# Gate and up products of one token group moved from the shared stage into the routing stage of a mixture-of-experts kernel

## The edit

The gate and up products of tokens 0 to 511 are computed by the experts' stage, between the pieces of the routing. The tokens are loaded and transposed there, the 11 weight chunks are loaded and split into high parts (ScalarE) and low parts (GpSimd), and each product of silu(gate) and up goes to a DRAM tensor `held` of 1408 x 512. The loops over the 16 placing rounds are unrolled and run in chunks 6 to 9, two rounds after the gate products and two after the up products. The shared stage runs 7 groups as before (tokens 512 on) and then one that loads `held`, splits it and makes the down products alone. The diff, cut to its core:

```diff
+    GT, SI = held.shape[1], sw_gate.shape[1] // P
...
+    FIRST = 6
+    def rounds_after(t, part):
+        at = 2 * (2 * (t - FIRST) + part)
+        return range(at, at + 2) if 0 <= at < ROUNDS else range(0)
...
 @block.sync (experts)
+        sp.dma_start(a_rows[:], attn[0:GT, :].rearrange("(s p) h -> p s h", p=P)).then_inc(a_rows_in, 16)
+        load_up(0)
+        load_up(1)
         load(0)
         sp.wait_ge(consts, 8)
         for j in range(FEWEST, NTILES):
             sp.dma_start(routed[...], zeros[:]).then_inc(filled, 16)
+        for t in range(SI):
+            if t + 2 < SI:
+                sp.wait_ge(a_wlo, t + 1)
+                load_up(t + 2)
+            sp.wait_ge(a_h_done, t + 1)
+            sp.dma_start(held[t * P:(t + 1) * P, :], a_h[t % 2][:]).then_inc(a_stored[t % 2], 16)
...
 @block.gpsimd
-        rounds(pool, times_token)
+        def up_low(t):
+            pool.wait_ge(a_whi, t + 1)
+            if t >= 2:
+                pool.wait_ge(a_u_mm, t - 1)
+            pool.tensor_tensor(a_lo[t % 2], a_raw[t % 2][:], a_hi[t % 2], ALU.subtract).then_inc(a_wlo, 1)
+        for t in range(FIRST + 1):
+            up_low(t)
+        for t in range(FIRST, SI):
+            for m in rounds_after(t, 0):
+                times_token(m, m % 2)
+            if t + 1 < SI:
+                up_low(t + 1)
+            for m in rounds_after(t, 1):
+                times_token(m, m % 2)
...
 @block.scalar
+        up_high(0)
+        up_high(1)
+        for t in range(SI):
+            act.wait_ge(a_g_mm, t + 1)
+            if t >= 2:
+                act.wait_ge(a_h_done, t - 1)
+            act.activation(a_silu[t % 2][:], a_ps_g[t % 2], ACT.Silu).then_inc(a_silu_done, 1)
+            if t + 2 < SI:
+                up_high(t + 2)
+            if t == SI - 3:
+                split(0, 0)
-        split(0, 0)
+        act.wait_ge(a_u_mm, SI)
         x_high(0)
...
 @block.vector
+        def up_h(t):
+            dve.wait_ge(a_silu_done, t + 1)
+            dve.wait_ge(a_u_mm, t + 1)
+            if t >= 2:
+                dve.wait_ge(a_stored[t % 2], 16 * (t // 2))
+            dve.tensor_tensor(a_h[t % 2][:], a_silu[t % 2][:], a_ps_u[t % 2], ALU.mult).then_inc(a_h_done, 1)
...
+        (up_h(0) to up_h(4) stand between the steps of the routing: after the first of the two maxima,
+         before the ranks, after the scan, after the bounds, after the first slots)
-        rounds(dve, hot_ones)
-        dve.wait_ge(id_mm, TOPK * NBLK)
-        dve.tensor_copy(token_of[:], ps_id).then_inc(ids_done, 1)
+        for t in range(FIRST, SI):
+            for m in rounds_after(t, 0):
+                hot_ones(m, m % 2)
+            up_h(t - 1)
+            for m in rounds_after(t, 1):
+                hot_ones(m, m % 2)
+            if t == FIRST + 3:
+                dve.wait_ge(id_mm, TOPK * NBLK)
+                dve.tensor_copy(token_of[:], ps_id).then_inc(ids_done, 1)
+        split(0, 0)
+        up_h(SI - 1)
...
 @block.tensor
+        for m in range(HT):
+            up_turn(m)
+        pe.wait_ge(a_xlo, HT)
+        for t in range(SI):
+            pe.wait_ge(a_wlo, t + 1)
+            if t >= 2:
+                pe.wait_ge(a_silu_done, t - 1)
+            up(t, 0, a_ps_g[t % 2], a_g_mm)
+            if t == FIRST:
+                pe.wait_ge(copied, 2)
+            for m in rounds_after(t, 0):
+                place_tokens(m, m % 2)
+            if t >= 2:
+                pe.wait_ge(a_h_done, t - 1)
+            up(t, 1, a_ps_u[t % 2], a_u_mm)
+            if t == 1:
+                rank()
+            for m in rounds_after(t, 1):
+                place_tokens(m, m % 2)
...
 shared
+    HELD = 1
-    NG = NTOK // GT
+    NG = NTOK // GT - HELD
...
 @block.sync (shared)
         groups(sp, group)
-        store(NG - 1)
+        for t in range(NI):
+            load_held(t)
+            if 0 <= t - 2 < GB:
+                store_block(NG - 1, t - 2)
+                load_residual(NG, t - 2)
+        store(NG)
...
 @block.vector (shared)
+        def group_held():
+            for t in range(NI):
+                n = NI * NG + t
+                dve.wait_ge(h_in[t % 2], 16 * (t // 2 + 1))
+                dve.wait_ge(y_mm, n if t == 0 else n - 1)
+                dve.tensor_copy(h_hi[t % 2][:], h_up[t % 2][:]).then_inc(hhi_done, 1)
+                dve.wait_ge(hhi_done, n + 1)
+                dve.tensor_tensor(h_lo[t % 2][:], h_up[t % 2][:], h_hi[t % 2][:], ALU.subtract).then_inc(h_split, 1)
+                if t < GB:
+                    add_chosen(NG - 1, t)
+            add_down(NG)
...
 @block.tensor (shared)
         groups(pe, group)
+        for t in range(NI):
+            down(NG, t)
```

More of the change, by code:

```diff
@@ L584, in _, with experts @@
         run_units(pe, step, -4, 5)
-def experts(nc, ctx, sems, keep, attn, w_gate, w_up, w_down, routed):
+def experts(nc, ctx, sems, keep, attn, w_gate, w_up, w_down, sw_gate, sw_up, held, routed):
     import concourse.bass as bass
@@ L651, in experts @@
     ps_y = [bank(f"ps_y{n}", [P, H]) for n in range(SB)]
+    GT, SI = held.shape[1], sw_gate.shape[1] // P
+    a_rows, a_raw = keep["ahead"]["rows"], keep["ahead"]["raw_gu"]
+    a_x_hi, a_x_lo = sb("a_x_hi", [P, HT, GT], f32r), sb("a_x_lo", [P, HT, GT], f32r)
+    a_silu, a_h = [sb(f"a_silu{n}", [P, GT], f32) for n in range(2)], [sb(f"a_h{n}", [P, GT], f32) for n in range(2)]
+    a_hi = [hi[1][n][:].rearrange("p k i -> p (k i)")[:, 0:2 * HT * P].rearrange("p (w k i) -> p w k i", w=2, k=HT) for n in range(2)]
+    a_lo = [lo[1][n][:].rearrange("p k i -> p (k i)")[:, 0:2 * HT * P].rearrange("p (w k i) -> p w k i", w=2, k=HT) for n in range(2)]
+    a_ps_t = [ps_t[n][:].rearrange("p k s -> p (k s)") for n in range(2)]
+    a_ps_g = [ps_h[n][:].rearrange("p k s -> p (k s)") for n in range(2)]
+    a_ps_u = [ps_h[2][:].rearrange("p k s -> p (k s)"), ps_y[0][:]]
+    a_rows_in, a_raw_in, a_stored = sem("a_rows_in"), [sem(f"a_raw_in{n}") for n in range(2)], [sem(f"a_stored{n}") for n in range(2)]
+    a_t_mm, a_g_mm, a_u_mm = sem("a_t_mm"), sem("a_g_mm"), sem("a_u_mm")
+    a_xhi, a_xlo, a_whi, a_wlo = sem("a_xhi"), sem("a_xlo"), sem("a_whi"), sem("a_wlo")
+    a_silu_done, a_h_done = sem("a_silu_done"), sem("a_h_done")
     chain, shifted, expd, both, ranked, copied, bounds_done = (sem(n) for n in (
@@ L724, in load, with load_up @@
             sp.dma_start(raw[2][0:I - FULL * P, FULL, :], w_down[bass.ds(e, 1), FULL * P:I, :].rearrange("e p h -> p (e h)")).then_inc(raw_in, 16)
+        def load_up(t):
+            for k, w in enumerate((sw_gate, sw_up)):
+                sp.dma_start(a_raw[t % 2][:, k, :, :], w[:, t * P:(t + 1) * P].rearrange("(k p) i -> p k i", p=P)).then_inc(a_raw_in[t % 2], 16)
+        sp.dma_start(a_rows[:], attn[0:GT, :].rearrange("(s p) h -> p s h", p=P)).then_inc(a_rows_in, 16)
+        load_up(0)
+        load_up(1)
         load(0)
@@ L747, in _ @@
         total = sp.value_load(keep["bounds"][0:1, NE:NE + 1], min_val=1, max_val=NTILES - 1)
+        for n in range(2):
+            sp.wait_ge(a_stored[n], 16 * ((SI - n + 1) // 2))
         keep["load_ahead"](sp)
@@ L772, in times_token @@
             pool.wait_ge(col_hot, m + 1)
-            of = token[:].rearrange("p k b -> p (k b)")[:, bass.ds(RO * m, RO)]
+            of = token[:].rearrange("p k b -> p (k b)")[:, RO * m:RO * (m + 1)]
             pool.tensor_tensor(token_at[n][:], token_at[n][:], each(of, NCOL), ALU.mult).then_inc(token_hot, 1)
-        rounds(pool, times_token)
+        def up_low(t):
[12 more added lines that the diff above has]
+                times_token(m, m % 2)
         pool.wait_ge(bounds_done, 1)
@@ L813, in _, with up_high @@
         act.activation(row["sge"][:], keep["logits"][:, :, NE], ACT.Exp, scale=-1.0).then_inc(expd, 1)
+        def up_high(t):
+            act.wait_ge(a_raw_in[t % 2], 16 * 2 * (t // 2 + 1))
+            if t >= 2:
+                act.wait_ge(a_u_mm, t - 1)
+            act.activation(a_hi[t % 2], a_raw[t % 2][:], ACT.Copy).then_inc(a_whi, 1)
+        for m in range(HT):
+            act.wait_ge(a_t_mm, m + 1)
+            act.activation(a_x_hi[:, m, :], a_ps_t[m % 2], ACT.Copy).then_inc(a_xhi, 1)
+        up_high(0)
[9 more added lines that the diff above has]
+                split(0, 0)
         act.sem_inc(y_done, SB)
         act.sem_inc(stored, 16)
-        split(0, 0)
+        act.wait_ge(a_u_mm, SI)
         x_high(0)
@@ L871, in _, with up_x_low @@
         B, R, S = big, row, small
+        def up_x_low():
+            for m in range(HT):
+                dve.wait_ge(a_xhi, m + 1)
+                dve.tensor_tensor(a_x_lo[:, m, :], a_ps_t[m % 2], a_x_hi[:, m, :], ALU.subtract).then_inc(a_xlo, 1)
+        def up_h(t):
[4 more added lines that the diff above has]
+            dve.tensor_tensor(a_h[t % 2][:], a_silu[t % 2][:], a_ps_u[t % 2], ALU.mult).then_inc(a_h_done, 1)
         link(dve.reduce_max(R["mx"][:], keep["logits"][:, :, 0:NE], AX.X))
@@ L878, in _ @@
```

(92 more changed lines are left out.)

## The program it belongs to

```python
h = attention(x, cond, Wq, Wo)                        # 4096 tokens x 512, all f32
probs = softmax(h @ gate_w.T)                         # 8 experts
top_w, top_i = top_k(probs, 2); top_w /= sum(top_w)
moe = sum over the two chosen experts e of top_w * ((silu(h @ w_gate[e]) * (h @ w_up[e])) @ w_down[e])   # inner 352
sh = silu(h @ sw_gate) * (h @ sw_up)                  # 512 -> 1408
shared_out = sh @ sw_down                             # 1408 -> 512
out = x + moe + shared_out * sigmoid(h @ shared_gate_w)
```

## Where the time went without the edit

| | before |
|---|---|
| device time, median of 3 runs | 2069.23 us (2065.56 to 2070.95) |
| span of the profiled execution | 2067.4 us |
| PE busy | 1920.6 us (93%) |
| DVE busy | 1061.5 us (51%) |
| ACT busy | 720.1 us (35%) |
| POOL busy | 591.3 us (29%) |
| PE busy and granted clock, 730 to 750 us | 4.53 of 20 us, 0.50 |
| 750 to 770 us | 4.96 of 20 us, 0.50 |
| 770 to 790 us | 13.48 of 20 us, 0.50 |
| 790 to 810 us | 8.33 of 20 us, 0.56 |
| 1370 to 1450 us (shared stage) | 80.00 of 80 us, 1.00 |

### One profiled run, no edit

How to read it: one execution, slowest core, us unless ns; L and a number is a source line. 1 busy time by engine, 2 the same in 40 slices (tenths; PEclk the granted TensorE clock), 3 DMA queues, 4 the chain that set the end, 5 groups by cost and what they waited for, 6 DMA issues and landing times. The chain is left out here.

```text
span 2067.4 us, 30281 instructions
## 1 busy us (share of the span) xinstructions
PE 1920.6 (93%) x10324; PEld 1418.9 (69%) x10325; DVE 1061.5 (51%) x1723; ACT 720.1 (35%) x1282; POOL 591.3 (29%) x433
## 2 busy tenths in 40 slices
PE   4999999999999836999999999799999999999996
PEld 2444444444444326999999999688888888888885
DVE  3788888787888455344443443444233332424333
ACT  1566666666666512324343332311101010101100
POOL 3556665666565413111111111001010100101010
PEclk9899999999999956999999999899999999999998
DMA  7765757576765033233332322523030211203021
GB/s 126 120 111 98 113 102 125 92 113 95 131 84 73 21 143 125 81 116 110 123 121 73 114 80 81 169 91 102 1 102 20 81 51 51 67 34 101 0 81 41
DMA packets 103041, 184.22 MB, mean 89 GB/s; under 512 B 10560, under 2 KB 31040, under 8 KB 102992
## 3 DMA queue, kind: packets, MB, share of 16 engines
q1 hardware_dynamic: 91952, 147.41, 32.3%
q0 software_dynamic: 11040, 36.18, 5.9%
HBM read 92.03 MB, written 40.37 MB: 64 GB/s over the span
## 5 line engine op out<-in xcount | busy, mean ns | idle before, releaser
L420 DVE TENSOR_REDUCE maxcol<-ps_m 128x1 f32<-128x512 f32 x512 | 337.5, 681 | 138.8 <-PE ps_m L562 133.1
L337 ACT ACTIVATE e<-ps_e 128x512 f32<-128x512 f32 x512 | 297.0, 596 | 188.4 <-PE ps_e L557 187.6
L1234 DVE TENSOR_TENSOR s_h_f<-s_silu,s_ps_u 128x512 f32<-128x512 f32 x88 | 60.6, 688 | 450.6 <-PE s_ps_u L1290 399.1
L148 POOL TENSOR_TENSOR e<-e 128x2048 f32<-128x2048 f32 x64 | 225.6, 3524 | 181.8 <-ACT e L337 181.5
L1202 ACT ACTIVATE s_silu<-s_ps_g 128x512 f32<-128x512 f32 x88 | 52.6, 598 | 608.1 <-PE s_ps_g L1290 600.5
L562 PE MATMUL ps_m<-kside,qside 97*128 97x512 f32 x512 | 224.7, 444 | 33.2 <-DVE maxcol L420 18.9
L1177 POOL DMA_INDIRECT s_chosen<-routed,s_slot_now x64 | 61.0, 952 | 670.0 <-DVE s_total L1265 659.4
L557 PE MATMUL ps_e<-qside,kside 98*128 98x512 f32 x512 | 237.7, 467 | 3.2 <-ACT e L337 2.4
L557 PEld LDWEIGHTS ps_e<-qside,kside 98*128 98x128 f32 x512 | 97.2, 191 | 192.3 <-ACT e L337 159.1
L964 DVE TENSOR_TENSOR e_h_f<-e_silu,e_ps_h 128x256 f32<-128x256 f32 (+1 forms) x108 | 45.1, 418 | 249.0 <-ACT e_silu L831 249.0
L562 PEld LDWEIGHTS ps_m<-kside,qside 97*128 97x128 f32 x512 | 101.0, 197 | 78.9 <-DVE maxcol L420 53.9
(11 more groups left out here) (203 smaller groups left out, 4040.8 us busy)
## 6 DMA issues: line engine op xcount, KB each, us to landing
routed<-e_y SPq DMA_DIRECT2D x36, 512.0 KB, 2.8
kside<-q_hi SPq DMA_DIRECT2D x64, 256.0 KB
qside<-qm_hi SPq DMA_DIRECT2D x64, 256.0 KB
x_f<-in_x SPq DMA_DIRECT2D x16, 512.0 KB, 3.4
kside<-q_lo SPq DMA_DIRECT2D x32, 256.0 KB
qside<-qm_lo SPq DMA_DIRECT2D x32, 256.0 KB
attn<-xo SPq DMA_DIRECT2D x32, 256.0 KB, 3.3
keep_rows<-attn SPq DMA_DIRECT2D x8, 1024.0 KB, 5.6
```

The source lines that it names most:

```text
L148: eng.tensor_tensor(into, into, e[k + 1][:, heads, :], ALU.add).then_inc(done, 1)
L337: act.activation(e[kb][:, g, :], ps_e[g % 2][:, :], ACT.Exp, scale=SCALE).then_inc(e_done, 1)
L420: dve.reduce_max(maxcol[par][:, g * KB + kb:g * KB + kb + 1], ps_m[g % 2][:, :], AX.X).then_inc(max_done, 1)
L1234: dve.tensor_tensor(h_f[:], silu[:], ps_u[:], ALU.mult).then_inc(h_done, 1)
```

## Forecast, written ahead of the run

TensorE was taken to limit the shared stage but not the routing stage. A gain of 54 us at the end less 40 us lost in routing, 14 us faster, was rounded to 2056 us, range 2036 to 2084.

## On the chip

New time over old: 0.996, so close to no change.

| | before | after |
|---|---|---|
| device time, median of 5 runs each | 2069.23 us (2065.56 to 2071.13) | 2059.99 us (2059.05 to 2060.82) |
| ratio, 95% interval | | 0.996 (0.9947 to 0.9972) |
| span of the profiled execution | 2067.4 us | 2058.2 us |

The account below looks back on a forecast made before the run.

Parts of the forecast that it names:

- 54 us gained in the shared stage: Shared stage: about 60 us of products and 2 us of transposes removed, 8 us given back; end gains 54 us.
- 40 us lost in the routing: Routing stage: first expert product comes at about 843 instead of 803.78 us, so 40 us are lost.
- what the last group gives back: Shared stage, held group: uncovered evictions, about 2 us of splitting and held loads between stores, estimated at 8 us in all.
- The wait for the evictions: Start of the held group: without products to cover VectorE, its first split waits for four evictions of 2.73 us.
- The first held product: Routing stage: first moved product at about 753 us, after loads of tokens and weights, transposes and splits.
- the rest, to the first expert product: End of the routing stage: the last chunk covers some of the gather's 13.6 us, so 8 us remain.
- the middle term: Routing stage, first to last moved product: products, low clock, third-chunk wait, ranks and placement, slow feeding; 82 us.
- the 60 us of products: Routing stage: the moved gate and up products add 60 us of TensorE work.
- 3 us for slow feeding: Routing stage: slow feeding of the moved products adds 3 us.
- VectorE working alone through the routing: Routing stage before the change: VectorE works alone until it writes the token list at 790.18 us, with TensorE mostly idle.
- The wait of the third weight chunk behind the zero fills: Routing stage: 5 us until the third weight chunk arrives behind the zero stores.
- The other outcome that the forecast named: Routing stage: low clock, products at 0.43 us, some 50 us more, kernel about 2106 us; slower was given 0.22.

## Afterwards

### Why the prediction came out right, and where its terms were off

**The main cause.** The kernel is 9.2 us faster (2069.23 to 2059.99 us) because the shared stage, where TensorE is the limit, lost 45.9 us by moving one group's gate and up products away, while the routing stage, where TensorE was mostly idle, grew by only 35.1 us; another 3.5 us went to a late weight load in the experts' stage. That leaves some 7.3 us; the other 1.8 us lie ahead of the change, in the attention, and are not shown to come from it. The forecast of 2056 us had the direction and the main mechanism, 54 us gained in the shared stage and 40 us lost in the routing. Measured were 45.9 us gained, 35.1 us lost in the routing, and 3.5 us lost in the experts' stage that the forecast did not have. That it came within 4 us is partly luck: a gain 8 us too large stood against a loss 5 us too large. (Its own sum, 14 us off 2069.23, gives 2055 and not 2056 us.)

**The shared stage's gain was forecast 8 us too large; the mis-sized term is what the last group gives back.** This is the group whose gate and up products moved away, so that it only projects down. What it loses was put at 8 us for evictions, splits and loads between stores, and measured 16 us: the group takes 45.9 us for 30 us of products, 10.2 us of it waits and most of the rest products at the low clock (0.43 and not 0.23 us apart). The forecast saw that held chunks are loaded between stores, but not that SyncE, which issues in order, waits there for each store to land before it may issue the residual load, with the next held load behind it. With the residual loads moved five chunks later, and nothing else, the group took 36.7 us and the kernel 2052.04 us. So 9.1 of the 16 us were that order. The wait for the evictions, where the last full group hands over to this one, came as forecast in kind: 3.9 us of idle TensorE.

**The routing stage came out near its sum, but not for the reasons in it.** The first held product was forecast about 16 us after the stage's first load and came after 14.5; from the first to the last of the moved products 82 us were forecast and 82.3 measured; the rest, to the first expert product, was 4.8 us and not 8. There the gather ahead of the first tile is faster, 7.2 us from the token list to the first transpose of gathered rows where it was 10.1 us before; why was not tried. That the middle term fits is luck. The sum reads as if the 60 us of products were its main part, with 3 us for slow feeding. It is not so: with one matmul in place of 12, some 55 us of TensorE work less at 0.227 us each, the stage took 98.7 us and not 101.5, though TensorE, at the low clock, was then busy less than half of the time from 768 us on. The products fill time that the stage needs anyway once loads, splits and stores are woven into the routing.

What the feeding cost can be read from the trace of that kernel with one matmul, where VectorE works nearly without a break from 766 us to the token list at 823 us. Its stage is 32.3 us longer than before the change. Of these, 16.6 us are the excess of eight small VectorE instructions that met a subtraction of GpSimd (the low parts of the weight chunks), 7.5 us are VectorE's eleven products of silu and up, and 5.0 us its wait for the third weight chunk. With the one matmul and with subtractions a quarter as long the stage fell by another 13.1 us; with all products in place and the subtractions done by VectorE itself it fell from 101.5 to 94.7 us. So GpSimd's subtractions lengthen the stage. In which way they do is shown only in part: they stop VectorE, but while tokens are placed GpSimd also multiplies one tile per round, in order behind them, and both runs took away both. The forecast spoke of VectorE working alone through the routing; in the trace before, GpSimd was busy 14.21 of 22 us between 768 and 790 us, and the change put the subtractions on it.

With the subtractions on VectorE, TensorE is busy 35.28 of 36 us while tokens are placed and is the limit there again. So the two limits were close to each other, and the terms of the sum did not add, they overlapped.

**The wait of the third weight chunk behind the zero fills was forecast at 5 us; it is 4.7.** In the trace it is 3.8 us of idle TensorE, and products behind it at the low clock. With the fills issued later, one behind each of the first nine stores of moved products, the stage took 96.8 us and not 101.5.

**Not forecast: the experts' first tile.** The second expert's weights were issued behind the last store of the moved products, and TensorE stood still for 3.85 us in the middle of the first tile. With these weights issued earlier the experts' stage went from 497.9 to 492.6 us, which shows the cause; but the earlier split on VectorE made the routing stage 3.0 us longer.

**The other outcome that the forecast named did not come.** It was a clock that stays low through the routing stage, with some 50 us more. Granted were 0.86 between 750 and 768 us, 0.92 to 790 and 1.00 to 826: the first moved products came 0.43 us apart, and 5 us after the first of them 0.23 us, the 2.4 GHz level.

### What to carry to other kernels

Work moved from a stage where an engine is full to one where it is idle can cost there mostly what feeds it (loads, splits, evictions), as here, where leaving out 55 us of its own work shortened the stage by 2.8 us; look at the engine that does the feeding, and at what its neighbours do to it. In a queue that issues in order, keep waits for stores behind the loads that the limiting engine needs next; here four loads moved back gave 9.1 us in the trace, as much as the whole change. When work is taken off an engine that covered what others do between two groups, that appears as waiting, so add it up line by line.

### What the runs showed of the hardware

VectorE instructions of 0.17 to 0.7 us took 1.8 to 2.9 us when they met a subtraction of GpSimd over 128 x 1024 elements (2.4 us), and ended up to 0.6 us behind it. In the kernel after, a copy of 8 elements started at 768.30 us and took 2.22 us, while GpSimd's subtraction ran from 768.07 to 770.49 us. The product of silu (SBUF) and up (PSUM) was not held up: one that started at 766.26 us, inside a subtraction that ran from 765.76 to 768.11 us, took 0.69 us. GpSimd and VectorE:

```profile
765.76 2.35 POOL L808 TENSOR_TENSOR e_lo_g<-keep_raw_gu,e_hi_g 128x1024 fp32r<-128x1024 f32 x1 [13.42 <-ACT e_hi_g L861]
768.07 2.42 POOL L808 TENSOR_TENSOR e_lo_u<-keep_raw_gu,e_hi_u 128x1024 fp32r<-128x1024 f32 x1
...
766.26 0.69 DVE L946 TENSOR_TENSOR e_a_h<-e_a_silu,e_ps_y 128x512 f32<-128x512 f32 x1 [2.71 <-ACT e_a_silu L872]
...
768.30 2.22 DVE L987 COPY e_scan<-e_scan 128x8 f32<-128x8 f32 x1
```

The Trainium skill, "SBUF — State Buffer", section "Who interferes with whom", says that the port pair which VectorE and GpSimd share is an exclusive lock, and that a VectorE instruction with two SBUF inputs, or in a two-port mode, blocks for the whole of a GpSimd instruction that reads SBUF and came first. The trace agrees: the copy ended 0.03 us after the subtraction, and the product with one input in PSUM ran on beside one.

After 4.65 us of idle TensorE in the group that only projects down, the next 15 products or so came 0.43 us apart and then 0.23 us; the clock granted from 2022 to 2028 us was 0.50, the 1.2 GHz level. After the 3.93 us of idle time ahead of the group's first product, the first five distances were 0.22 to 0.34 us, and only then came some eight of 0.38 to 0.43 us. By an estimate from these distances, 0.2 us more for each product, the two waits cost about 3 and 1.6 us beyond themselves.
